# Windowed layers as one stage each, and the head loop of the delta rule written out

## The edit

`local_attention`, `join`, `gated_gelu` and the closing `join` of a layer become one stage, `windowed_layer`. The attention's output is added to `x_tok` tile by tile by VectorE, straight from PSUM, where ScalarE copied it to `branch` before. As soon as a group of four tiles is finished, its shift, statistics, normalisation, transposes and the write of `xn_chan` are issued between the windows of later tiles, for three of the four groups. The two up projections of the first chunks lie in the last two windows' places, and the rest of the gated GELU follows with the down projections and the closing join's transposes placed between up projections. The biases are added by GpSimd during the attention, the constants are loaded ahead with the other weights, and the second layer takes the layer norm that closes the sublayer into its stage. In the delta rule the loop over heads 1 to 6 is written out on TensorE, ScalarE, GpSimd and VectorE; its instructions' order is unchanged. The loop of the DMA queue stays.

```diff
--- before.py
+++ after.py
...
-def local_attention(core, name, layer, own):
+def windowed_layer(core, name, own, own_gelu, kept=None):
...
+                def root_of_group(g):
+                    r, minus = rstd[:, group(g)], minus_mean[:, group(g)]
+                    pool.wait_ge(moments_ready, g + 1)
+                    nc.gpsimd.tensor_scalar(r, moments[:, group(g), 1], 1e-5, None, ALU.add).then_inc(var_ready, 1)
+                    pool.wait_ge(var_ready, g + 1)
+                    nc.gpsimd.tensor_tensor(r, r, power[:, 0:T], ALU.pow).then_inc(rstd_ready, 1)
+                    nc.gpsimd.tensor_scalar(minus, moments[:, group(g), 0], -1.0, None, ALU.mult
+                                            ).then_inc(minus_ready, 1)
+                    pool.wait_ge(rstd_ready, g + 1)
+                    pool.wait_ge(minus_ready, 2 * g + 1)
+                    nc.gpsimd.tensor_tensor(minus, minus, r, ALU.mult).then_inc(minus_ready, 1)
+
+                def add_bias(g):
+
+                    x = core.x_tok[:, group(g), :]
+                    pool.wait_ge(shifted, g + 1)
+                    pool.wait_ge(first_ready, g + 1)
+                    if g == 0:
+                        pool.wait_ge(gelu_loaded, own_gelu.count["loaded"])
+                    bias = row[:].unsqueeze(1).broadcast_to([P, GROUP, D])
+                    if kept is None:
+                        nc.gpsimd.tensor_tensor(x, x, bias, ALU.add).then_inc(biased, 2)
+                        return
+                    k = kept[:, group(g), :]
+                    nc.gpsimd.tensor_tensor(k, k, bias, ALU.add).then_inc(biased, 1)
+                    pool.wait_ge(biased, 2 * g + 1)
+                    nc.gpsimd.tensor_tensor(x, x, k, ALU.add).then_inc(biased, 1)
+
...
                 def window(w):
+                    for g in group_at(w, 5): add_bias(g)
...
+                    for g in group_at(w, 3): root_of_group(g)
 
                 windows(window)
+                root_of_group(B - 1)
+                add_bias(B - 1)
+                if join_up:
+                    join_up.prepare(pool)
+                    for g in range(B):
+                        join_up.root(pool, g)
 
             @block.tensor
...
                 def project_out(tile):
                     pe.wait_ge(heads_ready, tile + 1)
-                    at_least(pe, out_copied, tile)
+                    at_least(pe, added, tile)
+                    if tile >= GROUP and tile % GROUP == 0:
+                        pe.wait_ge(parts_ready, tile // GROUP)
+                        pe.wait_ge(second_ready, tile // GROUP)
+                    if tile >= GROUP and tile % GROUP == 1:
+                        pe.wait_ge(normed, tile // GROUP)
                     for pair in range(PAIRS):
                         tick = nc.tensor.matmul(out_bank[:, 0:D], heads_out_t[:, pair, :], w_out[:, pair, :],
                                                 start=(pair == 0), stop=(pair == PAIRS - 1))
                     tick.then_inc(out_ready, 1)
+
+                def shift_half(g):
+
+                    pe.wait_ge(added, GROUP * (g + 1))
+                    nc.tensor.matmul(shift_bank[:, 0:GROUP * HALF * 2], step[:, 0, :],
+                                     core.x_tok[:, group(g), D // 2:D], start=True, stop=False)
+                    nc.tensor.matmul(shift_bank[:, D // 2:GROUP * HALF * 2], step[:, 1, :],
+                                     core.x_tok[:, g * GROUP:(g + 1) * GROUP - 1, D // 2:D],
+                                     start=False, stop=True).then_inc(shifted, 1)
+
+                def turn_operand(g):
+                    pe.wait_ge(added, min(GROUP * (g + 1) + 1, TILES))
+                    pe.wait_ge(first_ready, g + 1)
+                    pe.wait_ge(second_ready, g + 1)
+                    for t in range(GROUP):
+                        tick = nc.tensor.transpose(out_bank[:, bass.ts(t, P)], operand[:, g * GROUP + t, :],
+                                                   core.identity[:])
+                    tick.then_inc(turned, 1)
+
+                def up(g, c):
+
+                    n, rows = CHUNK * g + c, rows_of(c)
+                    x = core.xn_chan[:, bass.ts(g, N)]
+                    if n == 0:
+                        pe.wait_ge(exp_ready, PAIRS * TILES)
+                    if c == 0:
+                        pe.wait_ge(normed, g + 1)
+                    at_least(pe, gelu_ready, n - 1)
+                    nc.tensor.matmul(gate_banks[n % 2][0:rows, :], w1[:, HID + c * P:HID + c * P + rows], x
+                                     ).then_inc(gate_ready, 1)
+                    at_least(pe, hidden_ready, n - 1)
+                    nc.tensor.matmul(up_banks[n % 2][0:rows, :], w1[:, c * P:c * P + rows], x).then_inc(up_ready, 1)
+
+                def down(g):
+                    pe.wait_ge(hidden_ready, CHUNK * (g + 1))
+                    if g == 0:
+                        pe.wait_ge(chan_ready[1], TILES)
+                        pe.wait_ge(raw_copied[2], TILES)
+                    elif g == 1:
+                        pe.wait_ge(pt_copied, PAIRS * TILES)
+                    else:
+                        pe.wait_ge(summed, g - 1)
+                    for t in range(GROUP):
+                        for c in range(CHUNK):
+                            rows = rows_of(c)
+                            tick = nc.tensor.matmul(y_banks[g % 2][:, bass.ts(t, P)], hidden[0:rows, g % 2, c, bass.ts(t, P)],
+                                                    w2[0:rows, c, :], start=(c == 0), stop=(c == CHUNK - 1))
+                    tick.then_inc(y_ready, 1)
+
+                def turn_sum(g):
+                    if g == 0:
+                        pe.wait_ge(heads_ready, TILES)
+                    elif g == 1:
+                        pe.wait_ge(normed, B)
+                    else:
+                        pe.wait_ge(join_up.evacuated if join_up else sum_evacuated, g - 1)
+                    bank = turn_banks[g % 2]
+                    if join_up:
+                        join_up.turn(pe, g, bank)
+                        return
+                    pe.wait_ge(summed, g + 1)
+                    for t in range(GROUP):
+                        tick = nc.tensor.transpose(bank[:, bass.ts(t, P)], core.x_tok[:, g * GROUP + t, :],
+                                                   core.identity[:])
+                    tick.then_inc(sum_turned, 1)
 
                 def window(w):
                     for tile in at(w, 1): project(tile, 2)
                     for tile in at(w, 0): project(tile, 1)
                     for tile in at(w, 3): transpose(tile, 2)
                     for tile in at(w, 3): product(tile, 1)
+                    for g in group_at(w, 4): shift_half(g)
+                    for g in group_at(w, 5): turn_operand(g)
+                    if w == TILES + 2: up(0, 0)
                     for tile in at(w, 1): to_chan(tile, 0)
                     for tile in at(w, 2): scores(tile, 3)
                     for tile in at(w, 3): transpose(tile, 3)
                     for tile in at(w, 3): product(tile, 2)
                     for tile in at(w, 2): transpose(tile, 0)
                     for tile in at(w, 3): product(tile, 3)
+                    if w == TILES + 2: up(0, 1)
 
                 pe.wait_ge(loaded, own.count["loaded"])
+                pe.wait_ge(gelu_loaded, own_gelu.count["loaded"])
                 windows(window)
+                up(0, 2)
+                shift_half(B - 1)
+                up(1, 0)
+                down(0)
+                up(1, 1)
+                up(1, 2)
+                turn_operand(B - 1)
+                up(2, 0)
+                down(1)
+                up(2, 1)
+                up(2, 2)
+                up(3, 0)
+                turn_sum(0)
+                down(2)
+                up(3, 1)
+                up(3, 2)
+                turn_sum(1)
+                down(3)
+                turn_sum(2)
+                turn_sum(3)
 
...
-                def copy_out(tile):
-                    act.wait_ge(out_ready, tile + 1)
-                    nc.scalar.copy(core.branch[:, tile, :], out_bank[:, 0:D]).then_inc(out_copied, 1)
+                def second_half(g):
+                    act.wait_ge(minus_ready, 2 * (g + 1))
+                    for t in range(GROUP):
+                        i = g * GROUP + t
+                        tick = nc.scalar.activation(operand[:, i, D // 2:D], shift_bank[:, t * (D // 2):(t + 1) * (D // 2)],
+                                                    ACT.Identity, bias=minus_mean[:, i:i + 1], scale=rstd[:, i:i + 1])
+                    tick.then_inc(second_ready, 1)
+
+                def scale_operand(g):
+                    act.wait_ge(turned, g + 1)
+                    nc.scalar.activation(core.xn_chan[:, bass.ts(g, N)], out_bank[:], ACT.Identity,
+                                         bias=column[:, 1, :], scale=column[:, 0, :]).then_inc(normed, 1)
+
```

(165 more changed lines are left out.)

78 lines of the change are left out of this document (removed).

## What the kernel has to compute

```python
# x: 4 sequences of 512 tokens, 128 channels, float32
x = _layernorm(x + _L1_attn_ref(x, ...))
x = _layernorm(x + _L1_ffn_ref(x, ...))     # DEPTH = 2 layers
x = _layernorm(x + _L2_attn_ref(x, ...))
...
def _layer(x, wqkv, qs, ksc, wo, lg, lb, w1, b1, w2, b2):
    h = shift_token(x)                      # channels 64.. come from the token before
    q, k, v = jnp.split(h @ wqkv, 3, axis=-1)
    q, k = l2norm(q) * qs, l2norm(k) * ksc  # 8 heads of 64
    q, k = rotary_xpos(q, k)
    o = local_attention(q, k, v)            # WINDOW = 64, softmax over the last 64 keys and itself
    x = x + o @ wo
    h = shift_token(x)
    h = (h - mu) / jnp.sqrt(var + 1e-05) * lg + lb
    a, g = jnp.split(h @ w1 + b1, 2, axis=-1)      # 341 columns each
    x = x + (a * jax.nn.gelu(g)) @ w2 + b2
    return x
...
# _L3_attn_ref: gated delta rule, 8 heads of 128
def step(S, inp):
    q_t, k_t, v_t, beta_t, alpha_t = inp
    S = S * alpha_t[..., None, None]
    kv = jnp.einsum('bhk,bhkv->bhv', k_t, S)
    S = S + jnp.einsum('bhk,bhv->bhkv', k_t, (v_t - kv) * beta_t[..., None])
    return (S, jnp.einsum('bhk,bhkv->bhv', q_t, S))

```

## Baseline

| | before |
|---|---|
| median of 3 runs | 2583.38 us (2582.77 to 2584.91) |
| profiled execution, time / span | 2583.61 us / 2581.8 us |
| PE (TensorE matmul) busy | 2345.7 us, 91% |
| DVE (VectorE) busy | 1705.7 us, 66% |
| ACT (ScalarE) busy | 1379.6 us, 53% |
| POOL (GpSimd) busy | 599.6 us, 23% |
| granted TensorE clock, mean of the span | 0.938 |

### Profiler output for the unedited kernel

One profiled execution on the slowest core, in us unless ns is written; L12 is line 12 of the kernel. 1 busy time (PEld: TensorE's weight loads), 2 busy tenths in 40 slices (PEclk: granted clock), 3 DMA queues, 4 the chain that ended last, 5 costly groups with the idle time before them and its releaser, 6 DMA issues. The chain is left out here.

```text
span 2581.8 us, 44841 instructions
## 1 busy us (share of the span) xinstructions
PE 2345.7 (91%) x14697; PEld 1589.2 (62%) x14697; DVE 1705.7 (66%) x3758; ACT 1379.6 (53%) x3649; POOL 599.6 (23%) x557
## 2 busy tenths in 40 slices
PE   7998997999999998997799865479999999999877
PEld 4555664454444444665366534368888888888754
DVE  3666544676766777994599746657777677777634
ACT  5775222777777766884488624234444444444322
POOL 0000001000000007761576412123333232332300
PEclk9999998999999998998799976689999999999969
DMA  4100000000000000000000000001001001001000
GB/s 144 31 1 1 13 20 6 5 5 4 4 4 4 4 0 1 1 2 3 2 2 1 3 1 1 0 35 38 23 17 37 21 17 38 28 10 39 1 1 16
DMA packets 22722, 37.67 MB, mean 15 GB/s; under 512 B 5633, under 2 KB 15905, under 8 KB 20545
## 3 DMA queue, kind: packets, MB, share of 16 engines
q1 hardware_dynamic: 22592, 36.06, 4.2%
HBM read 34.87 MB, written 1.18 MB: 14 GB/s over the span
## 5 line engine op out<-in xcount | busy, mean ns | idle before, releaser
L810 DVE TENSOR_REDUCE full_neg_max<-psum 128x2 f32<-128x1024 f32 x128 | 156.7, 1225 | 96.8 <-PE psum L653 96.8
L2721 PE MATMUL psum<-delta_inverse,delta_defect 128*128 128x128 f32 x1280 | 177.4, 282 | 3.7 <-ACT delta_defect L2848 3.4
L760 ACT ACTIVATE full_probs<-psum,full_neg_max 128x512 f32<-128x512 f32 x256 | 174.6, 692 | 2.1 <-DVE full_neg_max L810 2.1
L2710 PE MATMUL psum<-delta_system,delta_inverse 128*128 128x128 f32 x1280 | 172.8, 278 | 0.9 <-DVE delta_inverse L2991 0.9
L664 PEld LDWEIGHTS psum<-identity,full_probs 128*128 128x128 f32 x1024 | 112.1, 140 | 96.3 <-issue 92.3
L2710 PEld LDWEIGHTS psum<-delta_system,delta_inverse 128*128 128x128 f32 x1280 | 156.4, 191 | 22.2 <-DVE delta_inverse L2991 19.3
L2721 PEld LDWEIGHTS psum<-delta_inverse,delta_defect 128*128 128x128 f32 x1280 | 155.2, 191 | 16.7 <-ACT delta_defect L2848 16.7
L2991 DVE SCALAR_TENSOR_TENSOR delta_inverse<-delta_inverse,psum 128x512 f32<-128x512 f32 x160 | 109.9, 687 | 69.8 <-PE psum L2721 68.9
L653 PE MATMUL psum<-full_k_chan,full_q_chan 64*128 64x512 f32 x512 | 146.0, 648 | 0.9 <-ACT full_v_tok L727 0.7
L2949 DVE SCALAR_TENSOR_TENSOR delta_kq<-psum,rule_w_conv,delta_kq 128x511 f32<-128x511 f32 (+2 forms) x192 | 139.8, 742 | 0.2
L664 PE MATMUL psum<-identity,full_probs 128*128 128x128 f32 x1024 | 138.0, 278 | 1.3 <-ACT full_probs_t L753 1.3
(11 more groups left out here) (397 smaller groups left out, 5865.7 us busy)
## 6 DMA issues: line engine op xcount, KB each, us to landing
delta_decay<-decay_rows SPq DMA_DIRECT2D x8, 1024.0 KB, 5.3
delta_product<-decay_rows SPq DMA_DIRECT2D x8, 1024.0 KB, 4.6
eight_w<-in_w_experts SPq DMA_DIRECT2D x8, 384.0 KB, 3.0
all_pairs_w_land<-in_w_attn SPq DMA_DIRECT2D x8, 256.0 KB, 2.6
rule_w_in<-in_w_in SPq DMA_DIRECT2D x8, 256.0 KB, 2.5
window_w_qkv<-in_w_qkv_local SPq DMA_DIRECT2D x2, 768.0 KB, 4.4
x_tok<-in_tokens SPq DMA_DIRECT2D x4, 256.0 KB, 3.7
past_weights<-in_w_attn SPq DMA_DIRECT2D x4, 256.0 KB, 4.2
```

The lines of the kernel that those rows point to most:

```text
L760: nc.scalar.activation(probs[:, s % P_RING, h, :], score_banks[s % 2][:, h, :], ACT.Exp, bias=neg_max[:, s % STEPS, h:h + 1], accum_out=ro ...
L810: nc.vector.tensor_reduce(neg_max[:, s % STEPS, :], score_banks[s % 2], AX_X, ALU.max, negate=True).then_inc(max_ready, 1)
L2710: tick = nc.tensor.matmul(defect_bank[:, bass.ts(t, P)], x[:, t, :], w[:, t, :])
L2721: tick = nc.tensor.matmul(r_bank[:, bass.ts(t, P)], defect[:, t, :], x[:, t, :])
```

## On the chip

Change in run time: -0.19%.

| | before | changed |
|---|---|---|
| median of 12 runs | 2585.21 us (2582.45 to 2588.45) | 2579.83 us (2574.80 to 2587.09) |
| ratio | | 0.9981, 95% interval 0.9973 to 0.9990 |
| profiled execution, time / span | 2583.61 / 2581.8 us | 2579.07 / 2577.3 us |

The account below looks back on a forecast made before the run. TensorE was taken to bound both parts. Savings of 20 us in layer one and 23 less 3 in layer two, with nothing from the delta rule, summed to about 40 us: 2543 us, range 2530 to 2560.

Parts of the forecast that it names:

- What the merge saves outside the windows: Behind the attentions: layer one's 71 us shrink to 41, layer two's about 80 to 41 plus 6 for closing statistics.
- a second bias addition on GpSimd: In layer two: 3 us taken off the 23 us saved there.
- What the norm costs inside the windows: In each layer's attention windows: 10 us added, put from 4 us of matmul and 9 us of VectorE in layer one.
- The way to be slower that the prediction named: Attention: norm's chain delays next output projection and maxima, 8 us at six insertions, plus GELU; about 2590 us; slower 0.04.
- The delta rule's written-out loop: In the delta rule: writing out the loop gives nothing either way, as loop overhead is hidden and no wait is left.
- The rival explanation, that full windows simply grow by the added work: Attention windows, from the experiments and not the prediction: the loss is the inserted work itself; no chance was given.

## Looking back

### Why the prediction was wrong

The main cause of the measured outcome: the merged stage won 71 us outside the attention tiles and lost 66 us inside them. Most of those 66 us are not work but waits in the engines' in-order queues, and a lower clock behind them. Moving three inserted operations to other places in the order, with no work added or removed, took the kernel from 0.9981 of the time before to 0.9816 of it, 2537.1 us, and gave back 37 of the 66 us in the traces.

- **What the merge saves outside the windows: right in kind, too low in size.** The prediction had 71 us behind the first attention shrink to 41, and about 80 behind the second to 47. That is 30 and 33 us, less 3 for a second bias addition on GpSimd, 60 in all. Measured between the same points of both traces: 33.9 and 37.4 us, 71.3 in all, of which 4.8 are up projections that only moved into the windows. The joins' loads, stage boundaries and slow matmuls (clock 0.50 to 0.60 in the joins) did go, and in the first layer the gated GELU and what follows it run at clock 0.97 where the GELU alone had 0.88.

- **What the norm costs inside the windows: wrong, and this step sinks the sum.** The prediction put 10 us on each layer, from three quarters of the join's TensorE and VectorE time. It measured 31.4 and 34.4 us. For the first layer, TensorE's busy time in the tile windows rose from 162.78 to 176.77 us and its idle time from 2.4 to 19.8 us. With the orders moved, the same instructions take 170.56 us at clock 1.00. So the 31.4 us are 17.4 of waiting, 6.2 of slower clock (176.77 - 170.56) and 7.8 of TensorE work, which includes the up projections moved there. The 10 us were enough for the work and had no term for the rest. Over both layers this step was short by 46 us. The 11 us that the savings outside came out above the forecast hid part of it, and that was luck: 35 us were missing in the end.

- **Why the work waits.** In the program, GpSimd's root of a group stands at the end of one window, and VectorE's statistics that feed it stand in the next, so GpSimd had to wait. In the first layer's second group it stood 6.8 us at the wait for a group's moments while the next tile's k work was ready behind it. Its norm root came late, VectorE waited 1.9 us for it, and the addition and the group's normalisation that follow in VectorE's order came late too. TensorE waited up to 4.8 us at the operand's transposes. With the group's root alone moved behind the next tile's products, GpSimd's wait for the moments fell from 20.5 to 8.4 us per layer and the kernel took 2559.3 us. With VectorE's normalisation alone moved ahead of the window's other work, it took 2556.1 us. The two together took 2542.1 us. With ScalarE's order moved as well it was 2537.1 us, a difference that isn't resolved. About 6 us of added waiting stay in the first layer with all three moved; which orders would remove them is open.
  The Trainium skill, "PSUM — Partial Sum Buffer", section "Engine vs sequencer instructions", says that the queues of ScalarE, VectorE and GpSimd are strict FIFO. The trace agrees, in that group: while GpSimd waited for the moments, the next tile's k had been there for 6 us; while VectorE waited 1.88 us for the norm root, the output projection that its next addition needs had ended 2.2 us before the wait did; neither engine ran the ready operation first.

- **The clock.** The granted clock was 1.00 up to a wait of 4.7 us at the transposes and 0.59 on average in the 5.6 us behind it. The whole interval has 0.83, where the kernel before has 1.00, and with the orders moved, which leaves a wait of 1.5 us there, it is 1.00 again. The long wait thus costs twice. By the Trainium skill, "TensorE: Matmul & The Clock Gate", section "Part 1: The HAM clock gate (the "warmup" mystery)", a hardware block sets the share of clock pulses that reach TensorE "based on how busy the PE has been recently", and the two states are 1.2 and 2.4 GHz. The trace agrees in direction: the fall from 1.00 came while TensorE stood still.

- **The way to be slower that the prediction named: right in kind and size, but not in its place, its chance and its total.** It had the norm's chain hold up the next group's first output projection and the maxima behind it, by 8 us at each of six insertions, and gave being slower a chance of 0.04. The six insertions cost 8.7, 10.5, 9.8, 10.4, 10.4 and 11.2 us. But TensorE waited 1.1 us per layer for the group's work ahead of an output projection, and 11.7 and 14.2 us ahead of the transposes of the normalised operand. The kernel still did not get slower, because the savings outside came to 71 us and not 60, and the first layer's GELU behind the windows ran at clock 0.97. What was named as an unlikely case should have been costed as the likely one: the order of each engine can be read from the program, and each inserted wait in it can be dated by the trace.

- **The delta rule's written-out loop: right as far as it is resolved.** The prediction gave it nothing, as TensorE is busy 89.96 of 90 us inside the loop. With the loop put back in the changed kernel the ratio was 0.9988 (0.9978 to 0.9998) against 0.9981 (0.9973 to 0.9990), not told apart. In the traces the delta rule's projections span 723.8 and 725.9 us with the loop and 723.5 to 726.1 us without it.

- **The rival explanation, that full windows simply grow by the added work: it holds for a part.** In the first layer 7.8 of the 31.4 us are added TensorE work. With all three orders moved an insertion costs 4.0 us, measured at the second group, where 10.5 were lost. And the norm taken out of the windows altogether, run bare behind them at 8.6 us a group, gives 2566.4 us. That beats the changed kernel and loses to the reordered one by about 29 us: interleaving is worth it only if the order is right.

### What to carry to other kernels

When work is inserted into a software pipeline whose engines each run one fixed order, cost each insertion by its longest wait, not by its busy time. For every engine, ask when the inserted operation's input is ready and what else stands behind it. Put an operation that waits for another engine behind the work that is ready, and an operation whose result TensorE needs ahead of the work that can wait. Price the bare alternative too: if the inserted part costs more than it does alone (here 9.7 us a group in the first layer's windows against 8.6 us behind them), the order is wrong.

### What the runs showed of the hardware that was not expected

The same short wait cost different clocks. At 1069.14 TensorE had waited 1.51 us for the copy of v, and the two matmuls behind it took 2.07 us; one group later, at 1125.35, it had waited 1.51 us again, and they took 1.12 us. What decides between them is not shown.

```profile
1069.14 2.07 PE L2114 MATMUL psum<-window_w_qkv,xn_chan 128*128 128x512 f32 x2 [1.51 <-ACT local_v_tok L2311]
...
1125.35 1.12 PE L2114 MATMUL psum<-window_w_qkv,xn_chan 128*128 128x512 f32 x2 [1.51 <-ACT local_v_tok L2311]
```
